# A wait for landed gathers in front of every second group, in the attention layer of a graph network

### What does this kernel compute?

```python
def _L1_gnn_ref(x, edge_index, edge_attr, Wq, bq, Wk, bk, We, be, Wv, bv):
    ...
    Q_h = (x @ Wq + bq).reshape(N, H, D)
    K_h = (x @ Wk + bk).reshape(N, H, D)
    V_h = (x @ Wv + bv).reshape(N, H, D)
    E = (edge_attr @ We + be).reshape(-1, H, D)
    src = K_h[src_idx]
    dest = Q_h[dst_idx]
    score = src * dest / jnp.sqrt(jnp.asarray(D, x.dtype))
    score = score * E
    score = jnp.exp(jnp.clip(score.sum(-1, keepdims=True), -5.0, 5.0))
    msg = V_h[src_idx] * score
    wV = jax.ops.segment_sum(msg, dst_idx, num_segments=N)
    Z = jax.ops.segment_sum(score, dst_idx, num_segments=N)
    h_out = wV / (Z + 1e-06)
    return h_out.reshape(N, H * D)

x = _layernorm(x + _L0_gnn_ref(...))
x = _layernorm(x + _L1_gnn_ref(x, edge_index, edge_attr_96, ...))
x = _layernorm(x + _L2_gnn_ref(...))
x = _layernorm(x + _L3_gnn_ref(...))
```

### What was edited?

Before it issues an even group n, from n = 4 on, POOL waits on the `gathered` semaphore of the ring slot of group n - 1 until that group's five gathers have landed. Groups with odd n are issued as before. Nothing else is changed.

```diff
                 for n in range(C * CG):
                     wait_alone(pool, A.used, n + (USED0 + 1 - KV_RING))
+                    if n >= 4 and n % 2 == 0:
+                        wait_alone(pool, A.gathered[(n - 1) % KV_RING], ((n - 1) // KV_RING + 1) * (16 * G))
                     for j in range(G):
                         col = n * G + j
                         pool.indirect_dma_start(
                             kv[:, n % KV_RING, j, :], None, kv_tab,
                             bass.IndirectOffsetOnAxis(ap=dst_all[:, col:col + 1], axis=0)
                             ).then_inc(A.gathered[n % KV_RING], 16)
```

### Where does the old version spend its time?

How to read it: one execution, slowest core, us unless ns; L and a number is a source line. 1 busy time by engine, 2 the same in 40 slices (tenths; PEclk the granted TensorE clock), 3 DMA queues, 4 the chain that set the end, 5 groups by cost and what they waited for, 6 DMA issues and landing times.

```text
span 1737.0 us, 26682 instructions
## 1 busy us (share of the span) xinstructions
PE 1103.6 (64%) x6454; PEld 827.1 (48%) x6454; DVE 1412.8 (81%) x3052; ACT 753.0 (43%) x1413; POOL 894.1 (51%) x824
## 2 busy tenths in 40 slices
PE   3788888836555555565555455555555666569987
PEld 2545555525444444454444333444443554447765
DVE  6789889838888888889897677777777887769998
ACT  5677777843222222222222333333333333248865
POOL 0000000027777777777777777777777877600000
PEclk9899999965555555555555555555555555579999
DMA  4000000036555545555555444544444555400000
GB/s 181 1 1 8 17 13 17 23 86 163 134 137 138 136 134 134 135 140 141 140 138 135 123 132 134 133 128 130 132 134 130 134 137 152 98 6 2 1 15 15
DMA packets 132223, 168.85 MB, mean 97 GB/s; under 512 B 61668, under 2 KB 102722, under 8 KB 131618
## 3 DMA queue, kind: packets, MB, share of 16 engines
q1 hardware_dynamic: 93250, 88.12, 18.3%
q0 software_dynamic: 38880, 79.68, 17.8%
HBM read 155.11 MB, written 12.58 MB: 97 GB/s over the span
## 4 chain that ended last, share of the span: by engine, by line
DVE 32%; POOL 21%; issue 16%; PE 11%; ACT 9%; DMA 7%; ACTq 2%; DVEq 1%; SPq 0%; POOLq 0%
POOL area L774 21%; DMA area<-kv_tab,dst_all 6%; ACT counts L817 4%; PE bank L1208 4%; DVE ya L2284 3%; DVE msg L2214 3%; DVE area L2221 2%; DVE sc L2225 2%; DVE agg L2204 2%; PE bank L1483 2%; DVE agg L2214 2%; DVE msg L2204 2%; ACT area L825 2%; ACTq L461 2%; DVE msg L2209 2%
## 5 line engine op out<-in xcount | busy, mean ns | idle before, releaser
L774 POOL DMA_INDIRECT area<-kv_tab,dst_all x810 | 890.5, 1099 | 619.5 <-issue 601.9
L1422 PEld LDWEIGHTS bank<-w_edge_t,ya 97*128 97x128 f32 x1620 | 356.9, 320 | 31.6 <-DMA ya<-ea_in 13.8
L1422 PE MATMUL bank<-w_edge_t,ya 97*128 97x96 f32 x1620 | 356.3, 404 | 13.2 <-DMA ya<-ea_in 13.2
L1439 PE MATMUL bank<-msg,oh_b 128*128 128x312 bf16 x405 | 119.6, 443 | 225.9 <-DVE msg L2214 225.9
L1439 PE MATMUL bank<-agg,oh_b 128*128 128x312 bf16 x405 | 116.6, 433 | 168.0 <-DVE agg L2214 168.0
L1940 DVE TENSOR_TENSOR area<-area,bank 128x480 f32<-128x480 f32 x162 | 105.8, 653 | 141.2 <-DMA area<-kv_tab,dst_all 72.5
L1056 ACT ACTIVATE agg<-sc 128x40 f32<-128x40 f32 x81 | 19.4, 239 | 395.5 <-DVE sc L2228 395.5
L1056 ACT ACTIVATE msg<-sc 128x40 f32<-128x40 f32 x81 | 19.4, 240 | 387.7 <-DVE sc L2228 387.7
L1439 PEld LDWEIGHTS bank<-msg,oh_b 128*128 128x128 bf16 x405 | 42.9, 122 | 271.9 <-DVE msg L2214 123.3
L1208 PE MATMUL bank<-area,agg 128*128 128x300 f16 x816 | 146.9, 311 | 30.1 <-ACT counts L817 19.5
L1633 DVE TENSOR_TENSOR area<-agg,key 128x1200 f16<-128x1200 f16 x204 | 150.1, 778 | 0.0
(11 more groups left out here) (241 smaller groups left out, 1931.8 us busy)
## 6 DMA issues: line engine op xcount, KB each, us to landing
ya<-ea_in SPq DMA_DIRECT2D x162, 240.0 KB, 3.0
agg<-slot_row SPq DMA_DIRECT2D x162, 157.5 KB
area<-kv_tab,dst_all POOLq DMA_INDIRECT x810
q_land<-q_tab SPq DMA_DIRECT2D x486, 7.9 KB
sum<-agg SPq DMA_DIRECT2D x3, 1261.0 KB, 11.7
kv_tab<-msg SPq DMA_DIRECT2D x25, 96.0 KB, 1.6
q_tab<-msg SPq DMA_DIRECT2D x25, 72.0 KB, 1.6
flush<-sum SPq DMA_DIRECT2D x27, 52.0 KB
```

What stands on the lines that cost most here:

```text
L774: pool.indirect_dma_start(kv[:, n % KV_RING, j, :], None, kv_tab, bass.IndirectOffsetOnAxis(ap=dst_all[:, col:col + 1], axis=0)).then_inc( ...
L1422: last = nc.tensor.matmul(E_ps[u][:, j * D:(j + 1) * D], ea[0:D + 1, g % EA_RING, j * P:(j + 1) * P], w_edge_t[:, :], start=True, stop=True)
L1439: last = nc.tensor.matmul(acc[:, 0:3 * WT].rearrange("p (d k) -> p d k", k=3), oh_b[:, g % 2, j, :], halves_2[g % 2][:, j, :, 1:4], start= ...
```

### What were the times without the change?

| | before |
|---|---|
| time, median of 3 runs | 1745.9 us (1736.5 to 1747.0) |
| the profiled execution's own time | 1738.7 us |
| its span | 1737.0 us |
| DVE busy | 1412.8 us, 81% |
| PE busy | 1103.6 us, 64% |
| POOL busy | 894.1 us, 51% |
| ACT busy | 753.0 us, 43% |
| share of POOL's gathers in the chain that ended last | 21% |
| share of "issue" in that chain | 16% |
| share of the gathers' DMA in that chain | 6% |

### Did it help?

Change in run time: +8.4%.

| | before | after |
|---|---|---|
| time, median | 1744.4 us (10 runs, 1734.1 to 1747.3) | 1887.5 us (10 runs, 1884.3 to 1893.3) |
| span of the profiled execution | 1737.0 us | 1883.4 us |
| POOL: sum of the 810 gathers | 890.5 us | 855.2 us |
| POOL: start of first and last gather | 377.4, 1513.4 us | 373.7, 1660.4 us |
| DVE busy | 1412.8 us | 1412.2 us |

The ratio is 1.0838, with a 95% interval of 1.0812 to 1.0864: the change costs 143 us.

The account below looks back on a forecast made before the run. The prediction took POOL's issuing of gathers to bound the attention stage. From 1745.9 us it added 190 us for 79 waits and took off 20 us for shorter gathers: about 1916 us, range 1880 to 1945 us.

Parts of the forecast that it names:

- POOL's issuing sets the pace: Attention stage: POOL's issuing was taken as the bound, 810 gathers at 1.10 us plus 0.30 us between filling 1136 us.
- Each wait costs 2.4 us, 190 us in all: POOL's 79 waits before even groups: 3.67 + 0.1 - 1.36 = 2.4 us each, 190 us added.
- Shorter gathers give 20 us back: After each wait the third and fourth gather, not the fifth, meet DVE's subtract: quarter microsecond saved, 20 us in all.
- The sum: Whole kernel: 1745.9 + 190 - 20 = about 1916 us.
- The other side: Attention stage: DVE mostly sets the pace, waits use only its backlog, kernel stays near 1746 us; within 1%: 2%.

### Why was the prediction right, and where a term was off?

The main cause of the 143 us is that POOL, the engine that issues the gathers and sets the pace of the attention stage, now stands still 79 times until a group's last gather has landed and POOL has started again. That added 186.1 us of idle time. With the same waits asking for groups that had long landed, the kernel took 1741.0 us against 1741.3 us before, so the wait instruction costs nothing that can be measured; with the waits one gather later, the added idle time fell to 103.2 us and the kernel took 1803.1 us.

*POOL's issuing sets the pace.* This step of the forecast was right. With DVE's compare and both subtracts cut to a fifth, DVE lost 245.5 us of work, but the span fell by 114.8 us, close to the 105.8 us that POOL's gathers lost.

*Each wait costs 2.4 us, 190 us in all.* Right in size: 186.1 / 79 = 2.36 us. But its terms were off and nearly cancelled. The forecast took 3.67 us from the last gather's start to its landing, read from a single gather, and 0.1 us for POOL to start again; from these it took off the 1.36 us after which the next gather would have started anyway. In the trace of the changed kernel the means over the 79 waits are 3.09 us, 0.78 us and 1.51 us (1.21 us for the gather and 0.30 us after it): 3.09 + 0.78 - 1.51 = 2.36 us. The 0.1 us is how quickly DVE starts after a landing; POOL took 0.78 us in 78 of the 79 waits. The landing came 0.58 us sooner than forecast. The single reading was not far off for the kernel before, where the same 79 gathers landed after 3.51 us on average, but with the waits they landed sooner; why is not shown. That the errors cancelled to 0.05 us a wait is luck.

*Shorter gathers give 20 us back.* This is the term that was mis-sized: they gave 35.3 us. A gather takes 0.95 us, but longer when it starts inside certain DVE instructions. The forecast knew only one of these, the second subtract (1.31 us), and expected that the waits would shift POOL so that other gathers of a group meet it. The first subtract, the compare and one multiply stretch gathers as well (44.6 of the 124.4 us before). With the waits the stretch from the first subtract and the compare fell from 19.1 to 2.1 us, that from the multiply rose from 25.5 to 46.4 us, and that from the second subtract fell from 79.8 to 40.7 us. The last isn't because gathers dodged it: 151 started inside it, against 153 before, but on average 0.71 us after its start instead of 0.44 us. The forecast also had the start of a group wrong. Mean duration of the gathers by their place in the group of five, in us, worked out from the trace (the waits stand before even groups):

```
                 1st    2nd    3rd    4th    5th
even, before    1.01   1.04   1.11   1.07   1.22
even, after     1.28   0.96   1.19   0.98   1.02
odd,  before    1.08   1.03   1.06   1.09   1.28
odd,  after     0.95   0.96   0.99   1.03   1.21
```

The first gather after a wait became longer, since the landing that frees POOL also lets DVE start, and DVE is in its multiply when POOL begins (in 66 of the 81 even groups). That costs 81 x (1.279 - 1.015) = 21 us. All other places together gave 57 us. The third gather after a wait now meets the second subtract, as forecast (it starts inside it in 68 of the 81 even groups, 9 before; 1.19 against 1.11 us). The fourth, which was forecast too, hardly does (3 groups). The fifth gather of the even groups is nearly free of it (8 groups, 37 before), but that of the odd groups meets it more often (69, against 40), only nearer its end. With the compare and the first subtract narrowed the balance turned over (gathers 26.2 us longer with the waits, which cost 208 us), so the 35.3 us are the outcome of one alignment of two engines, and the right sign of the forecast's 20 us is in part luck.

*The sum.* 1916 us were forecast and 1887.5 us measured. Of the 28.5 us between them, 15 are the gathers, 4 the waits (190 against 186), 4 the stage's earlier start and shorter end, 1.5 the kernel before (1745.9 against 1744.4 us), and 3 lie between the difference of the spans and that of the medians. The stage's first gather started between 372.0 and 380.3 us in eight traces whose code up to there is the same, so the earlier start is scatter.

*The other side.* Had DVE set the pace, the waits would have used up only its backlog and the time would have stayed near 1746 us. It rose by 8.4%, so the waits stood on the limiting engine.

### What carries over to other kernels?

A wait on the engine that sets the pace costs what is left of the awaited latency, plus that engine's own restart (here 3.09 - 1.51 us and 0.78 us); a wait for something already there was free here. The same wait moved one instruction later, with work of its own to hide in, lost 83 of 186 us of its idle time. Take the latency from many instances and the restart from the engine that will wait, not from its neighbour. Where two engines slow each other, a change of phase can move the time in either direction: over the four pairs of kernels here, with the waits and without, the sum of the gathers moved by -39 to +26 us. Give such a term a range that spans zero.

### What did the runs show of the hardware?

From a landing to the next gather POOL took 0.78 us in 78 of the changed kernel's 79 waits. DVE, idle and waiting for the same landing, took 0.1 us.

A gather's bar on POOL, 0.95 us in the median, is not its transfer. In the kernel before, the first packet began 1.81 us after the gather's start (median of 810), when POOL had long gone on to the next. The Trainium skill explains this in "Perfetto Trace Analysis", section "DMA Instruction — SWDGE (GPSIMD)": the profiler's end of such an instruction is the end of descriptor generation, not of the data movement. The trace agrees: with the waits, the landing came 2.73 us after the start of a gather whose bar was 1.06 us long.

How strongly DVE's instructions with two inputs in SBUF hold up the issue of gathers was not expected: 124 us in the kernel before, 7% of its time. With three of these instructions cut to a fifth, 106 us of them went.
